# Relation sums kept and turned in f32, and rows' three parts sent to the same PSUM columns, in a stack of four graph layers

### What does this kernel compute?

```python
def _L1(vertices, edges, weight, bias):
    agg = segment_sum(vertices[src], dst)
    deg = segment_sum(ones, dst)
    return (agg * clip(deg, 1) ** -0.5) @ weight.T + bias

def _L2(x, edge_weight, W, b):
    return segment_sum(x[edge_src] * edge_weight[:, None], edge_dst) @ W.T + b

def _rgcn_conv(x, src, dst, edge_type, inv_deg, basis, comp, root, bias):
    xs = x[src]
    c = comp[edge_type]
    m = c[:, 0:1] * (xs @ basis[0])
    for b in range(1, 4):
        m = m + c[:, b:b + 1] * (xs @ basis[b])
    agg = segment_sum(m * inv_deg[:, None], dst)
    return agg + x @ root + bias
# x = x + rgcn(relu(rgcn(h, ..., basis1, ...)), ..., basis2, ...), 8 relations
```

### What was edited?

In the relation passes the window's eight sums `Zs` stay f32. Four f32 transposes turn two relations each, and four f32 products with the paired weights `Wpair` follow; only the window's own rows (`Zh`) still go by three bf16 parts. In the weight and the counting pass the three parts of a row are sent by three products to the same 64 (or 65) PSUM columns, and VectorE adds those to the sum with no reduction. The addition of the weight pass is issued before `weigh`.

```diff
         WSTART = [0, WIDE, WIDE + DIM, WIDE + 2 * DIM, WIDE + 2 * DIM + (RELS + 1) * DIM]
+        Wpair = sb("Wpair", [P, 2, RELS // 2, DIM])
...
-        CW = PARTS * CV
+        CW = PARTS * DIM + 1
...
         Zs = cv.take(RELS * DIM).rearrange("p (r c) -> p r c", r=RELS)
-        Zr = cv.take(RELS * DIM).rearrange("p (r c) -> p r c", r=RELS)
-        Zp = cv.take((RELS + 1) * RW, bf16).rearrange("p (r c) -> p r c", r=RELS + 1)
-        ZT = cv.take((RELS + 1) * 2 * P, bf16).rearrange("p (r b n) -> p r b n", r=RELS + 1, b=2)
+        Zh = cv.take(RW, bf16)
+        ZT = cv.take(RELS // 2 * P).rearrange("p (j n) -> p j n", n=P)
+        ZTh = cv.take(2 * P, bf16).rearrange("p (b n) -> p b n", b=2)
...
-                mlink(pool.memset(c_W3m, 0.0))
-                mlink(pool.memset(c_W3m[:, :, DIM:CV], 1.0))
+                mlink(pool.memset(c_W3m[:, :, PARTS * DIM:CW], 1.0))
                 pool.wait_ge(f_mg, 16 * 3 * MC)
-                split_few(c_Gm, c_Rm, c_W3m, DIM, CV, 2 * CV, 0)
+                split_few(c_Gm, c_Rm, c_W3m, DIM, DIM, 2 * DIM, 0)
...
-                    with pool.Fori(0, WINDOWS) as d:
-                        pool.wait_ge(z_mid, d + (n - 3) * WINDOWS + 1)
-                        pool.tensor_tensor(Zp[:, 0:RELS, 0:DIM], Zr, Zp[:, 0:RELS, 2 * DIM:3 * DIM],
-                                           ALU.subtract).then_inc(z_low, 1)
...
-                    def high_of_sums(dx):
+                    def own_rows(dx):
+
                         act.wait_ge(z_s, dx + (o * WINDOWS + 1))
-                        act.activation(Zp[:, RELS, :], Hp[:, bass.ds(dx, 1), 0:RW].rearrange("p w c -> p (w c)"), ACT.Copy)
-                        act.activation(Zp[:, 0:RELS, DIM:2 * DIM], Zs, ACT.Copy).then_inc(z_hi, 1)
-
-                    def middle_of_sums(dx):
-                        act.wait_ge(z_rest, dx + (o * WINDOWS + 1))
-                        act.activation(Zp[:, 0:RELS, 2 * DIM:3 * DIM], Zr, ACT.Copy).then_inc(z_mid, 1)
+                        act.activation(Zh, Hp[:, bass.ds(dx, 1), 0:RW].rearrange("p w c -> p (w c)"),
+                                       ACT.Copy).then_inc(z_hi, 1)
 
                     def turned_sums(dx, b):
-                        act.wait_ge(z_t, dx * 3 + (o * WINDOWS * 3 + b + 1))
-                        m = 1 if b == 2 else 4
-                        act.activation(ZT[:, 4 * b:4 * b + m, :, :].rearrange("p r b n -> p (r b n)"),
-                                       psb[6 + b % 2][:, 0:m * 2 * P], ACT.Copy).then_inc(z_tc, 1)
+                        act.wait_ge(z_t, dx * 2 + (o * WINDOWS * 2 + b + 1))
+                        if b == 0:
+                            act.activation(ZT.rearrange("p j n -> p (j n)"), ps[6][:, :], ACT.Copy).then_inc(z_tc, 1)
+                        else:
+                            act.activation(ZTh.rearrange("p b n -> p (b n)"), psb[7][:, 0:2 * P], ACT.Copy).then_inc(z_tc, 1)
...
-                                    high_of_sums(dx - 1)
-                                if g == 1:
-                                    middle_of_sums(dx - 1)
+                                    own_rows(dx - 1)
                                 if g == 3:
                                     turned_sums(dx - 1, 0)
                                     turned_sums(dx - 1, 1)
-                                if g == 4:
-                                    turned_sums(dx - 1, 2)
...
-                    last = pe.matmul(ps[5][:, 0:RW], w_OB[i][:, k, :], Wall3[i][:, k, :], start=(i == 0 and k == 0), stop=(i == 2 and k == GS[g] - 1))
+                    for a in range(PARTS):
+                        last = pe.matmul(ps[5][:, 0:DIM], w_OB[i][:, k, :], Wup[i][:, k, a, :],
+                                         start=(i == 0 and k == 0 and a == 0),
+                                         stop=(i == 2 and k == GS[g] - 1 and a == PARTS - 1))
                 last.then_inc(b_scat, 1)
...
-                to = ps[6][:, 0:CW]
                 pe.wait_ge(f_whole, n + (NN + 3))
                 if g == 0:
                     pe.wait_ge(f_accout, dx * 2 + (2 * WINDOWS + 2))
                 for k in range(GS[g]):
                     c = G0[g] + k
-                    rhs = Hp[:, c, 0:CW] if c < WINDOWS else \
-                        Hp[:, bass.ds(dx, 1), 0:CW].rearrange("p w c -> p (w c)")
-                    last = pe.matmul(to, AB[g % 3][:, k * P:(k + 1) * P], rhs, start=(g == 0 and k == 0), stop=False)
+                    for a in (2, 1, 0):
+                        v = CV if a == 2 else DIM
+                        rhs = Hp[:, c, a * DIM:a * DIM + v] if c < WINDOWS else \
+                            Hp[:, bass.ds(dx, 1), a * DIM:a * DIM + v].rearrange("p w c -> p (w c)")
+                        last = pe.matmul(ps[6][:, 0:v], AB[g % 3][:, k * P:(k + 1) * P], rhs,
+                                         start=(g == 0 and k == 0 and a == 2), stop=False)
                 last.then_inc(f_scat, 1)
                 if g == NG - 1:
                     pe.wait_ge(f_misc, 2)
                     pe.wait_ge(f_ohm, dx + (WINDOWS + 1))
                     for m in range(MC):
-                        last = pe.matmul(to, c_OM[:, m, :], c_W3m[:, m, :], start=False, stop=(m == MC - 1))
+                        for a in (0, 1, 2):
+                            v = CV if a == 2 else DIM
+                            last = pe.matmul(ps[6][:, 0:v], c_OM[:, m, :], c_W3m[:, m, a * DIM:a * DIM + v], start=False,
+                                             stop=(m == MC - 1 and a == 2))
                     last.then_inc(f_sum, 1)
...
                     def turn_sums(dx, b):
-                        zs = dx * 3 + o * WINDOWS * 3
+
                         if b == 0:
-                            pe.wait_ge(z_low, dx + (o * WINDOWS + 1))
-                        if b == 1:
+                            pe.wait_ge(z_s, dx + (o * WINDOWS + 1))
+                            for j in range(RELS // 2):
+                                last = pe.transpose(ps[6][:, j * P:(j + 1) * P],
+                                                    Zs[:, 2 * j:2 * j + 2, :].rearrange("p r c -> p (r c)"), ident[:, :])
+                        else:
+                            pe.wait_ge(z_hi, dx + (o * WINDOWS + 1))
                             pe.wait_ge(z_done, dx + (o * WINDOWS + 1))
-                        if b == 2:
-                            pe.wait_ge(z_tc, zs + 1)
-                        for r in range(4 * b, min(4 * b + 4, RELS + 1)):
                             for half in range(2):
-                                to = (2 * (r % 4) + half) * P
-                                last = pe.transpose(psb[6 + b % 2][:, to:to + P],
-                                                    Zp[:, r, (1 - half) * DIM:(3 - half) * DIM], identb[:, :])
+                                last = pe.transpose(psb[7][:, half * P:(half + 1) * P],
+                                                    Zh[:, (1 - half) * DIM:(3 - half) * DIM], identb[:, :])
                         last.then_inc(z_t, 1)
 
                     def transform(dx):
-                        pe.wait_ge(z_tc, dx * 3 + (o * WINDOWS * 3 + 3))
-                        for r in range(RELS + 1):
-                            for a in range(PARTS):
-                                last = pe.matmul(ps[7][:, 0:DIM], ZT[:, r, a // 2, :],
-                                                 Wparts[:, a, WSTART[3 + o] + r * DIM:WSTART[3 + o] + (r + 1) * DIM],
-                                                 start=(r == 0 and a == 0), stop=(r == RELS and a == PARTS - 1))
+                        pe.wait_ge(z_tc, dx * 2 + (o * WINDOWS * 2 + 2))
+                        for a in range(PARTS):
+                            pe.matmul(ps[7][:, 0:DIM], ZTh[:, a // 2, :],
+                                      Wparts[:, a, WSTART[3 + o] + RELS * DIM:WSTART[3 + o] + (RELS + 1) * DIM],
+                                      start=(a == 0), stop=False)
+                        for j in range(RELS // 2):
+                            last = pe.matmul(ps[7][:, 0:DIM], ZT[:, j, :], Wpair[:, o, j, :], start=False,
+                                             stop=(j == RELS // 2 - 1))
                         last.then_inc(z_out, 1)
...
                                     turn_sums(dx - 1, 0)
                                     turn_sums(dx - 1, 1)
-                                if g == 4:
-                                    turn_sums(dx - 1, 2)
...
+            for t, half in enumerate((slice(0, DIM), slice(DIM, P))):
+                link(dve.tensor_copy(Wpair[half], Wr[half, :, 0:RELS, :].rearrange("p n (j t) o -> p n j t o", t=2)[:, :, :, t, :]))
...
                 def evict_parts(dx):
                     dve.wait_ge(b_scat, dx * 3 + (3 + 3))
-                    flink(dve.tensor_reduce(w_part, ps[5][:, 0:RW].rearrange("p (a c) -> p c a", a=PARTS), AX.X, ALU.add))
```

(70 more changed lines are left out.)

### What does the profiler show before the change?

One profiled execution on the slowest core, in us unless ns is written; L12 is line 12 of the kernel. 1 busy time (PEld: TensorE's weight loads), 2 busy tenths in 40 slices (PEclk: granted clock), 3 DMA queues, 4 the chain that ended last, 5 costly groups with the idle time before them and its releaser, 6 DMA issues.

```text
span 5917.4 us, 248557 instructions
## 1 busy us (share of the span) xinstructions
PE 4783.7 (81%) x93647; PEld 3944.7 (67%) x93647; DVE 4563.0 (77%) x10291; ACT 3312.4 (56%) x9407; POOL 1096.9 (19%) x1785
## 2 busy tenths in 40 slices
PE   2566666665699999958886999969999997999997
PEld 1334343433699999957775999956666665666665
DVE  8999999998766666678998999976666665666665
ACT  3566666654233333337774333357777776777776
POOL 2455555554000000000001222210000000000000
PEclk7777777777899999989998999989999998999999
DMA  1000000000577777730002444423333332323332
GB/s 44 1 1 1 1 1 1 1 1 14 166 230 224 226 228 224 228 117 1 0 0 64 118 118 120 119 66 83 85 83 84 85 83 78 83 83 85 83 85 74
DMA packets 305215, 501.28 MB, mean 85 GB/s; under 512 B 76918, under 2 KB 78454, under 8 KB 305126
## 3 DMA queue, kind: packets, MB, share of 16 engines
q1 hardware_dynamic: 303782, 499.39, 28.9%
q0 software_dynamic: 576, 0.52, 0.1%
q10 hardware_dynamic: 768, 0.16, 0.0%
HBM read 408.40 MB, written 91.57 MB: 84 GB/s over the span
## 4 chain that ended last, share of the span: by engine, by line
issue 41%; DVE 29%; PE 25%; DVEq 2%; DMA 1%; ACT 1%; POOL 1%; POOLq 0%; ACTq 0%; SPq 0%
PE PS L1170 9%; DVE agg L1686 7%; DVE arena L1650 6%; PE PS L1152 4%; PE PS L1156 4%; DVE Hp L1650 3%; DVE arena L1692 2%; DVE tmp L1650 2%; PE PS L1210 2%; PE PS L1224 1%; PE PS L1242 1%; DVE arena L2126 1%; DVE arena L2134 1%; PE PS L1284 1%; PE PS L1298 1%
## 5 line engine op out<-in xcount | busy, mean ns | idle before, releaser
L1650 DVE TENSOR_TENSOR arena<-iotab,arena 128x1024 bf16<-128x1024 bf16 (+6 forms) x1813 | 1685.7, 959 | 531.2 <-PE PS L1364 477.3
L925 ACT ACTIVATE arena<-PS 128x384 bf16<-128x384 f32 x2450 | 1077.1, 492 | 520.4 <-PE PS L1357 507.4
L1364 PE MATMUL PS<-arena 32*128 32x193 bf16 (+1 forms) x41552 | 1080.6, 243 | 1.2 <-ACT arena L925 1.2
L764 ACT ACTIVATE arena<-PS,m 128x196 bf16<-128x196 f32 x1813 | 743.9, 429 | 547.2 <-POOLq L535 328.2
L1364 PEld LDWEIGHTS PS<-arena 32*128 32x128 bf16 x41552 | 815.6, 93 | 180.4 <-issue 140.3
L1357 PE MATMUL PS<-Hp,arena 128*128 128x192 bf16 (+1 forms) x4900 | 662.2, 250 | 113.6 <-DMA arena<-hots 58.6
L1038 PE MATMUL PS<-arena,tmp 128*128 128x262 bf16 x1813 | 507.2, 328 | 291.4 <-DVE tmp L1650 291.3
L1030 PE MATMUL PS<-agg,onesb 128*128 128x196 bf16 x1715 | 515.8, 302 | 203.7 <-ACT arena L764 200.7
L1170 PE MATMUL PS<-arena 128*128 128x68 f32 x4900 | 603.4, 277 | 0.0
L1031 PE MATMUL PS<-Hp,own_b 128*128 128x196 bf16 x1813 | 547.0, 305 | 54.9 <-DVE Hp L1650 53.6
L1170 PEld LDWEIGHTS PS<-arena 128*128 128x128 f32 x4900 | 570.9, 192 | 0.0
(11 more groups left out here) (360 smaller groups left out, 8233.7 us busy)
## 6 DMA issues: line engine op xcount, KB each, us to landing
arena<-hots SPq DMA_DIRECT2D x735, 256.0 KB, 2.7
arena<-codes SPq DMA_DIRECT2D x245, 512.0 KB
hots<-arena SPq DMA_DIRECT2D x245, 256.0 KB, 4.5
arena<-hots SPq DMA_DIRECT2D x147, 320.0 KB, 2.9
arena<-codes SPq DMA_DIRECT2D x49, 640.0 KB
hots<-arena SPq DMA_DIRECT2D x49, 320.0 KB, 4.5
rows_h<-Hn SPq DMA_DIRECT2D x4, 1568.0 KB, 9.1
rows_l<-Y SPq DMA_DIRECT2D x1, 1764.0 KB, 10.4
```

Of the source, the lines that this page charges most:

```text
L764: act.activation(junk[:, j % 4, :], ps[j % 4][:, 0:KEYS], ACT.Relu, bias=m256[:, 0:1], accum_out=rank[:, j:j + 1]).then_inc(k_rank, 1)
L925: act.activation(RG[g % 2][:, 2 * i:2 * i + 2, 0:RW], ps[q % 2][:, 0:2 * RW].rearrange("p (k c) -> p k c", k=2), ACT.Copy).then_inc(r_ev, 1)
L1364: last = pe.matmul(ps[2 + q][:, b * SW:b * SW + SW - o], one_hot[32 * q:32 * q + 32, b * P:(b + 1) * P], rows_of[32 * q:32 * q + 32, 0:SW ...
L1650: return dve.tensor_tensor(to.rearrange("p k (n t) -> p k n t", t=4), iota_of[:, 0:n].rearrange("p (n t) -> p n t", t=4)[:, None, :, :] .t ...
```

### How fast was the old version?

| what | value |
|---|---|
| median of 3 runs | 5921.53 us |
| profiled execution | 5919.13 us, span 5917.4 us |
| busy TensorE / VectorE / ScalarE / GpSimd | 4783.7 / 4563.0 / 3312.4 / 1096.9 us |
| a relation window, near 4500 us | 19.52 us |
| a weight window, near 3600 us | 13.78 us |
| a counting window, near 2800 us | 9.58 us |
| granted TensorE clock, 4400 to 4700 us | 1.00 |
| mean of one product, bf16 64 columns (L1210) | 193 ns |
| mean of one product, bf16 192 columns (L1242) | 248 ns |
| mean of one instruction, f32 64 columns (L1224) | 277 ns |

### Faster or slower?

Change in run time: -2.5%.

The changed kernel takes 5774.08 us (median of 4 runs, 5773.39 to 5774.33) against 5921.75 us beside it: a ratio of 0.9751, 95% interval 0.9734 to 0.9768, 148 us less. The profiled execution spans 5772.4 us, 145.0 us less than before.

| stretch | before, us | after, us | difference |
|---|---|---|---|
| up to the first product of the counting pass | 2665.4 | 2666.1 | +0.7 |
| counting pass | 470.2 | 454.5 | -15.7 |
| between counting and weight pass | 63.8 | 63.1 | -0.7 |
| weight pass | 674.0 | 665.3 | -8.7 |
| between weight and relation passes | 65.6 | 65.7 | +0.1 |

What follows compares the result with a forecast made beforehand. The prediction took TensorE as busy most of a relation window and otherwise waiting, notably for ScalarE's copies. It summed 5921.5 - 113 (relation) - 27 (weight) - 20 (counting) to about 5762 us, range 5695 to 5825.

Steps and rivals of the forecast that it cites:

- The relation window: Relation passes, 98 windows: ScalarE's shorter copies end TensorE's wait, 0.4 us remaining at the gathers; 0.75 us of waits saved.
- The wait named in the profile: Relation window: TensorE's last two transposes wait for ScalarE's first copy of turned sums, idling TensorE for 0.93 us.
- Cheap f32 transposes: Relation window: an f32 transpose is one instruction, near a bf16 one; four take 0.2 to 0.45 us, about 0.5 us saved.
- The dearer transform: Relation window: four f32 products cost 0.91 us against 0.70 for 24; of that 0.2 us, 0.1 counts.
- The weight pass: 49 windows: TensorE's work stays, the 0.61 us wait for the reduction goes; about 0.55 us a window, 27 us.
- the wait for the bank: Weight pass: TensorE's 0.61 us wait for VectorE's reduction, said to go since one earlier addition frees the bank.
- The counting pass: 49 windows: VectorE loses the 0.36 us reduction, TensorE's added 0.3 us fits its idle time; 0.4 us a window, 20 us.
- its 113: Relation windows: net saving of 1.15 us in each of 98 windows, 113 us in all.

### Why was the prediction right?

The main cause: of the 148 us, 121 to 124 come from the relation passes, and most of that, 0.97 us in each window, from ScalarE. After each window's sums are turned, ScalarE copies them out of PSUM; meanwhile it evicts no gathered rows, and TensorE runs out of banks to gather into. The change cut this absence from 1.80 to 0.74 us in each of 98 windows. Two runs show the cause. With 0.79 us of it put back into the changed kernel by copies that nobody reads, the kernel took 79.5 us more. In the old kernel, with the last two transposes moved one group later, halving the copies (0.85 us less absence) took 82 us off. Both are about one for one.

Point by point:

- The relation window. The prediction took the shorter copies as the main gain, and held that a smaller wait would remain behind them. Right in kind, and undersized: it took 0.75 us of the waits, and they fell by 0.97 us, from 1.21 (1.01 us ahead of the last two transposes, and 0.20 behind) to 0.24.
- The wait named in the profile. TensorE's last two transposes showed 0.93 us of waiting for the first copy. Taking the wait away by moving them, with the copies unchanged, cost 16 us: the gathers then waited 1.01 us for the next eviction. The prediction listed that wait as its first loss; what had to shrink was ScalarE's time.
- Cheap f32 transposes. The prediction reasoned from one instruction at the kernel's start that they do not run as f32 products do, and expected 0.5 us saved. They are one instruction each at 0.124 us ((0.66 - 0.289) / 3), and with the two bf16 ones that are left they hold TensorE for 0.61 us. The eighteen of before held it for 1.03 us, and not for the 0.96 that the prediction took, which counted only fifteen steps for sixteen transposes. So 0.42 us was saved; the direction held, and the term was 0.08 us too large. This is read from the timelines; no run changed the transposes alone.
- The dearer transform. It grew by 0.23 us, as computed, but the prediction counted 0.1, holding that it lies ahead of the wait for VectorE's sums. That step failed. Behind the transform stand gathers and evictions, and in the old kernel their end and VectorE's fell together in the first pass, at 4509.35 us in one window. With two of the four f32 products left out the window lost 0.28 us in the first pass and all of 0.44 us in the second, 36 us in all. The three errors nearly cancel: 0.97 + 0.42 - 0.23 = 1.16 us, against 1.15 forecast and 1.14 measured in the first pass. In the second pass the window fell by 1.30 us, since 0.15 us ahead of the old transform went too; the prediction did not have these, and their cause is open.
- The ends of the relation passes. The prediction left them out. From the copy-out of the last window but one to the last addition the second pass took 11.97 us before and 7.66 after, 4.3 us less; from the first pass's last transform but one to the first gathers of the second pass it was 35.09 us before and 31.24 after, 3.8 less. The splitting over three engines is gone there: at the end of the second pass the first transpose starts 4.28 us behind VectorE's last scaling of the sums before, and 0.75 after.
- The weight pass. Twenty-four products of 64 columns cost nearly as much as eight of 192, as forecast (0.89 against 0.86 us). But the wait for the bank was to give back 0.55 us a window, 27 us, and the window fell by 0.17 us, the pass by 8.7. The step that failed is that freeing the bank earlier removes the wait. VectorE is busy for 567 of 630 us there, and once TensorE caught up, it waited for VectorE at two places, 0.17 and 0.20 us. With the 1.17 us comparison for overflow edges left out of 48 windows, both waits vanished, and the window fell from 13.61 to 13.22 us: 0.56 below the old kernel's 13.78, which is the gain that was forecast.
- The counting pass. The window fell by 0.34 us against 0.4 forecast, 15.7 us against 20. The prediction held that TensorE's added work fits its idle time. In part it did not: VectorE's stretch from the sum to its next comparisons fell by 0.52 us (0.97 to 0.45), but it now waits 0.75 us for TensorE's last product, where it waited 0.55. This is read from the timelines; no run tests it.

The sum of 5762 us lies 12 us below the measured 5774: 18 of it is the weight pass, 4 the counting pass, less some 8 to 11 us that the relation part gave above its 113. So the mechanism of the main gain was forecast, and that the total came this close is partly luck: a step that failed in the weight pass was offset by gains in the relation passes that nobody had counted.

### What carries over to other kernels?

When one engine both evicts the ring that feeds the matmuls and does other copies, every stretch in which it leaves the ring beyond the ring's slack, here some 0.7 us, is paid in full by TensorE; count the length of that stretch, not the wait that carries the largest number. Moving a waiting instruction helps only if the engine it waited for becomes free sooner. And before a removed wait is counted as gained, see how much idle time the next engine has: here VectorE had about 10% in the weight pass, and of a wait of 0.6 to 0.7 us the change gained 0.17.

### What did the runs show of the hardware?

- An f32 transpose of 128 x 128 is one instruction at a pace of 0.124 us, where an f32 product of 64 columns is two at 0.114 us each, 0.228 in all. The Trainium skill, "TensorE: Matmul & The Clock Gate", section Terms, says that on trn2 a transpose mode makes f32 four times faster. No run here shows that factor, since none has an f32 product of 128 columns to compare with.
- The pace of f32 products did not change between 64 and 68 columns. In the kernel before, sixteen instructions of 68 columns take 1.98 us (at 2001.20 us, in an earlier pass), as sixteen of 64 columns do in the weight pass. So no price by the column follows from them.
- A bf16 transpose still paces at 0.057 us ((1.07 - 0.222) / 15), less than half of an f32 one; f32 pays here because four replaced sixteen.
- Halving two copies of 1024 bf16 columns each took 0.85 us from ScalarE's absence, 0.83 ns a column (0.85 / 1024). One copy of 512 columns took 0.605 us in f32 and in bf16 alike (mean of the f32 copies put into the changed kernel; median of the halved bf16 copies). The Trainium skill, "ScalarE: Activation LUTs", section "Step-by-step: what each stage is for", states 0.833 ns per element for f32 and bf16 alike. The trace agrees. The change cut the columns to copy from 2048 to 512 for the relations' sums, by keeping one f32 value in place of its bf16 parts.
- Three accumulating products of 64 columns into the same PSUM columns cost nearly what one of 192 costs: 24 in 0.89 us against 8 in 0.86.
